# Score matmuls in pairs of PSUM banks, queries' halves first, dense work cut into pieces

## The edit

PSUM becomes three pairs of banks for the scores, the maxima's rows and the transposes of the result (`mrow`, `oT`), one single bank for all dense jobs, and `acc`. One maximum and one exp now work on a pair, 128 x 1024. Within a step: `st` pair, `sm` pair, `st` pair, `sm` pair, the product with V of the step before, then dense pieces. Items go by the half of the queries first, so there are four tiles each of keys and queries, the latter for one half. Queries, keys and mask rows are laid out in DRAM as they will be loaded, with 192 stores, and one load for 64 rows. Dense jobs are cut into pieces of at most 0.9 us by a table of costs and handed out by start and due step. Values have two buffers, and several dense tiles (values, projection) are taken two at a time. During the lead of 13 steps the jobs are the gates and some of the first unit's queries and all its values, instead of the second unit's queries and keys.

```diff
-BANKS = 7
+RING = 3
-SLOTS = 3
+SLOTS = 4
+PIECES = dict(mod=1, rows=1, lnT=1, qk=2, v=2, opT=1, proj=2, fc1=2, fc2=4)
+COST = dict(mod=0.9, rows=0.9, lnT=0.55, qk=0.86, v=0.86, opT=0.6, proj=0.86, fc1=0.86, fc2=0.86)
...
-                plan += [st[0], st[1], *sm[0], *sm[1], st[2], st[3], *sm[2], *sm[3], *extra]
-                if u + i + s > 0:
...
-                    plan.append(("pv", pu, pi, ps))
...
+        plan += [("st", u, i, s, 0), *maxima(ahead, 0), ("st", u, i, s, 1), *maxima(ahead, 1)]
+        if now > 0:
+            before = now - 1
+            plan.append(("pv", before // STEPS, before // KT % ITEMS, before % KT))
+        plan += max_rows(ahead - LAG)
...
+        room = min(room + rate, max(2.0, rate))
...
+            if entries[0][0] and room < entries[0][0] / 2:
+                break
+            cost, events = entries.pop(0)
+            room -= cost
+            plan += events
...
-        banks = [bank(f"bank{i}") for i in range(BANKS)]
+        pair = [bank(f"pair{i}", TILES) for i in range(RING)]
+        one = bank("one")
...
+        def wait_pair(eng, e):
+
+            if turn[e] >= RING:
+                before = ring[turn[e] - RING]
                 if before[0] == "st":
                     eng.wait_ge(exp_done, counts[before])
-                elif before[0] == "smax":
+                elif before[0] == "sm":
                     eng.wait_ge(mx_out, counts[before])
...
+        def wait_bank(eng, e):
+
+            n = jobs[e][0]
+            if n == early:
+                early_jobs_taken(eng)
+            elif n > early:
+                job_taken(eng, job_at[n - 1])
...
+                banks = wait_pair(pe, e)
+                for t in range(TILES):
+                    rows = slice(t * HALF, t * HALF + ROWS)
+                    mm = pe.matmul(banks[:, t, :], ks[g][rows, h, s * P:(s + 1) * P], qs[g][rows, h, :], start=True, stop=True)
+                mm.then_inc(st_full, 1)
...
-                act.activation(prob[:, step % 2, h, :], bank_of(e)[:, :], ACT.Exp).then_inc(exp_done, 1)
+                act.activation(prob[:, step % 2, h * TILES:(h + 1) * TILES, :], pair_of(e)[:, :, :], ACT.Exp).then_inc(exp_done, 1)
...
-                dve.tensor_reduce(mx[:, item(u, i) % 2, h * TQ + qt, kh:kh + 1], bank_of(e)[:, :], AX.X, ALU.max).then_inc(mx_out, 1)
+                dve.tensor_reduce(mx[:, item(u, i) % 2, :, h * TQ + qt, kh], pair_of(e)[:, :, :], AX.X, ALU.max).then_inc(mx_out, 1)
```

More of the change, by code:

```diff
@@ L45 @@
 PARTS = 2
-BLOCKS = (2, 1)
-ROW_MASK = sum(BLOCKS) * HD
+Q_ROWS = (0, 0, 1)
+K_ROWS = (0, 1, 0)
+ROW_MASK = len(Q_ROWS) * HD
 ROW_MAX = ROW_MASK + 1
 ROWS = ROW_MAX + PARTS
-ROW_ONES = 32
+STORES = 16 * len(Q_ROWS) * 2
 TILES = P // HALF
 PAIRS = HG // TILES
-BANKS = 7
+RING = 3
+PRO = 2 * RING + 1
 LAG = 2
@@ L63, with job @@
 ROWV = ("v0", "v1", "proj0", "proj1", "fc2", "gate_msa", "gate_mlp", "gamma", "beta", "ln_g", "ln_b")
+ROWS_KEPT = ("v0", "v1", "proj1")
+ROWS_FIRST = ("proj0", "fc2", "gate_msa", "gate_mlp", "gamma", "beta", "ln_g", "ln_b")
+PIECES = dict(mod=1, rows=1, lnT=1, qk=2, v=2, opT=1, proj=2, fc1=2, fc2=4)
+COST = dict(mod=0.9, rows=0.9, lnT=0.55, qk=0.86, v=0.86, opT=0.6, proj=0.86, fc1=0.86, fc2=0.86)
+GAP = None
+def job(kind, *args):
+    return [(COST[kind], [(kind, *args, p)]) for p in range(PIECES[kind])]
@@ new lines, in jobs_of, with norm, front @@
+def jobs_of(kind, u, many):
+    return [x for j in many for x in job(kind, u, j)]
+def norm(u, k, th):
+    return [(0, [("stats", u, k, th)]), GAP, (0, [("xn", u, k, th), ("bias_in", u, k, th)]), GAP,
+            *job("lnT", u, k, th, 0), *job("lnT", u, k, th, 1), GAP]
+def front(u, th):
+    steps = [*job("opT", u, th, 0), *job("opT", u, th, 1), GAP, *job("proj", u, 2 * th), *job("proj", u, 2 * th + 1)]
+    if u < B:
+        return steps + norm(u, 1, th)
+    return steps + [GAP, (0, [("stats", u, 1, th)]), GAP, *[(0, [("fin", u, t)]) for t in (4 * th, 4 * th + 1)], GAP,
+                    *[(0, [("fin", u, t)]) for t in (4 * th + 2, 4 * th + 3)]]
@@ new lines, in mlp, with tanh, gelu, weave @@
+def mlp(u, tb):
+    f = [job("fc1", u, tb, k) for k in range(4)]
+    def tanh(k):
+        return (0, [("tanh", u, tb, k)])
+    def gelu(k):
+        return (0, [("gelu", u, tb, k)])
+    first = [*f[0], *f[1], tanh(0), GAP, gelu(0), *f[2], tanh(1), GAP, gelu(1), *f[3], tanh(2), GAP, gelu(2), GAP, tanh(3), GAP, gelu(3), GAP]
+    return first, [x for t in range(2) for x in job("fc2", u, tb, t)]
+def weave(main, fill):
+    out, fill = [], list(fill)
+    for x in main:
+        if x is GAP and fill:
+            many = min(2, len(fill))
+            while fill[many - 1] is not GAP and is_job(fill[many - 1][1][0]) and not is_last(fill[many - 1][1][0]):
+                many += 1
+            out += fill[:many]
+            del fill[:many]
+        out.append(x)
+    return out + fill
@@ new lines, in dense @@
+def dense():
+    half = STEPS // 2
+    m = {(u, tb): mlp(u, tb) for u in range(B) for tb in range(TB)}
+    blocks = [(0, 46, [*[x for n in (2, 3) for b in range(B) for x in job("rows", n, b)], (0, [("bias_in", 0, 0, 0), ("bias_in", 0, 0, 1)]),
+                       *weave(norm(1, 0, 0), []), *weave(norm(1, 0, 1), jobs_of("qk", 1, (0, 4, 2, 6))), *jobs_of("qk", 1, (5, 7, 1, 3))])]
+    for u in range(B):
+        p = u * STEPS
+        v = jobs_of("v", u + 1, range(4)) if u == 0 else jobs_of("v", u + 1, (2, 3))
+        blocks += [(p + half + 2, p + STEPS - 4, weave(front(u, 0), v)),
+                   (p + half + 2, p + STEPS, weave(m[u, 0][0], []) + m[u, 0][1] + m[u, 1][0]),
+                   (p + STEPS + 2, p + STEPS + 12, weave(front(u, 1), m[u, 1][1])),
+                   (p + STEPS + 2, p + STEPS + 30, weave(m[u, 2][0], norm(u + 2, 0, 0)) + m[u, 2][1]),
+                   (p + STEPS + 2, p + STEPS + 36, weave(m[u, 3][0], jobs_of("qk", u + 2, (0, 4, 2, 6))) + m[u, 3][1]),
+                   (p + STEPS + 2, p + STEPS + STEPS - LEAD - 7,
+                    weave(norm(u + 2, 0, 1), jobs_of("v", u + 2, (0, 1))) + jobs_of("qk", u + 2, (5, 7, 1, 3)))]
+    p = 2 * STEPS
+    blocks += [(p + half + 2, p + STEPS - 4, weave(front(2, 0), jobs_of("v", 3, (2, 3)))),
+               (p + STEPS + 2, p + STEPS + half, front(2, 1)),
+               (p + STEPS + half + 2, p + 2 * STEPS - 2, front(3, 0))]
+    return blocks
@@ L66, in schedule @@
 def schedule():
     plan = []
[L74 to L106, removed]
@@ L108, in maxima, with add @@
+    def add(kind, *args):
+        plan.extend(e for _, es in job(kind, *args) for e in es)
     def maxima(step, k):
-        u, i, m = step // STEPS, step // KT % ITEMS, 4 * (step % KT) + k
+        u, i, m = step // STEPS, step // KT % ITEMS, 2 * (step % KT) + k
         if u >= UNITS:
             return []
-        return [("smax", u, i, m)] + ([("neg", u, i)] if m == 4 * KT - 1 else [])
+        return [("sm", u, i, m)] + ([("neg", u, i)] if m == 2 * KT - 1 else [])
     def max_rows(step):
@@ L129, in schedule @@
[L129 to L133, removed]
-    for step in range(LEAD):
[L135 to L172, removed]
-                plan += [st[0], st[1], *sm[0], *sm[1], st[2], st[3], *sm[2], *sm[3], *extra]
-                if u + i + s > 0:
-                    n = u * STEPS + i * KT + s - 1
-                    pu, pi, ps = n // STEPS, n // KT % ITEMS, n % KT
-                    plan.append(("pv", pu, pi, ps))
[L179 to L193, removed]
@@ L194, in schedule @@
-    plan += [("pv", u, ITEMS - 1, KT - 1), ("evac", u, ITEMS - 1), ("oT", u, ITEMS - 1)]
-    for steps in end[6:]:
-        plan += steps
-    return plan
+    plan += [("stats", 0, 0, 0), ("silu",), ("stats", 0, 0, 1), ("xn", 0, 0, 0)]
+    add("mod", 0)
+    for cc in range(CC):
+        add("lnT", 0, 0, 0, cc)
+    plan += [("quarter",), ("xn", 0, 0, 1)]
+    add("qk", 0, 0)
+    add("qk", 0, 4)
+    for cc in range(CC):
+        add("lnT", 0, 0, 1, cc)
+    plan.append(("mask",))
+    add("qk", 0, 5)
@@ new lines, in schedule @@
+    plan += [("kload", 0, 0), ("qload", 0, 0), ("kload", 0, 1), ("qload", 0, 1)]
+    add("mod", 1)
+    add("qk", 0, 2)
+    add("qk", 0, 6)
+    add("qk", 0, 7)
+    plan += [("kload", 0, 2), ("qload", 0, 2), ("kload", 0, 3), ("qload", 0, 3)]
+    side = [e for n in range(2) for b in range(B) for _, es in job("rows", n, b) for e in es]
+    side += [e for j in (1, 3) for _, es in job("qk", 0, j) for e in es]
+    side += [e for tp in range(4) for _, es in job("v", 0, tp) for e in es]
+    room = -(-len(side) // LEAD)
@@ new lines, in schedule @@
+    for step in range(LEAD):
+        plan += [*maxima(step, 0), *maxima(step, 1), *side[:room], *max_rows(step - LAG)]
+        del side[:room]
+    assert not side
+    blocks = dense()
+    room, loads = 0.0, []
+    for now in range(ALL):
+        u, i, s = now // STEPS, now // KT % ITEMS, now % KT
+        ahead = now + LEAD
```

(218 more changed lines are left out.)

386 lines of the change are left out of this document (188 added, 198 removed).

## What the kernel has to compute

```python
# layer 0, for each of 2 batch entries
h = modulate(layernorm(x), shift_msa, scale_msa)
q, k, v = split_heads(h @ qkv_w.T + qkv_b)              # 16 heads of 16
attn = softmax(where(mask, q @ k.T * HD ** -0.5, -1e9))  # 1024 x 1024 a head
x = x + gate_msa * ((attn @ v) @ proj_w.T + proj_b)
h = modulate(layernorm(x), shift_mlp, scale_mlp)
x = x + gate_mlp * (gelu(h @ fc1_w.T + fc1_b) @ fc2_w.T + fc2_b)
# layer 1: h = sln(x); att = softmax(q @ k.T) / 16; h1 = att @ v @ Wp.T + bp + x; out = sln(h1) + h1
```

## Where the time went without the edit

| | us | |
|---|---|---|
| median of three runs | 1047.54 | 1042.82 to 1047.95 |
| the profiled execution | 1047.98 | span 1046.0 |
| TensorE matmuls busy | 998.3 | 95% of the span |
| VectorE busy | 809.6 | 77% |
| ScalarE busy | 657.4 | 63% |
| GpSimd busy | 213.9 | 20% |
| maxima on VectorE, 1024 of 128 x 512 | 633.9 | 682 ns each |
| exp on ScalarE, 1024 of 128 x 512 | 528.6 | 608 ns each |
| product with V, 2048 matmul records | 277.9 | 603 ns each |

### Profiler output for the unedited kernel

How to read it: one execution, slowest core, us unless ns; L and a number is a source line. 1 busy time by engine, 2 the same in 40 slices (tenths; PEclk the granted TensorE clock), 3 DMA queues, 4 the chain that set the end, 5 groups by cost and what they waited for, 6 DMA issues and landing times.

```text
span 1046.0 us, 16257 instructions
## 1 busy us (share of the span) xinstructions
PE 998.3 (95%) x5424; PEld 475.2 (45%) x5424; DVE 809.6 (77%) x1539; ACT 657.4 (63%) x1314; POOL 213.9 (20%) x300
## 2 busy tenths in 40 slices
PE   5799999999999999999999999999999999999995
PEld 3544434334455555554344555545533443433432
DVE  4589899999888676676677976676668789999924
ACT  1012587787567676666656586685567566678782
POOL 5551400000004122123500141131143001100012
PEclk9896999999999999999989999999999999999998
DMA  8544360014110300002612003000028030300001
GB/s 283 139 158 123 77 179 2 2 38 89 32 32 1 62 2 2 1 1 77 178 33 63 2 2 61 2 2 1 2 102 182 2 62 22 67 17 2 2 2 40
DMA packets 27348, 56.04 MB, mean 54 GB/s; under 512 B 5649, under 2 KB 12819, under 8 KB 25599
## 3 DMA queue, kind: packets, MB, share of 16 engines
q1 hardware_dynamic: 26558, 53.29, 20.0%
q10 hardware_dynamic: 708, 1.72, 0.5%
HBM read 35.57 MB, written 18.90 MB: 52 GB/s over the span
## 4 chain that ended last, share of the span: by engine, by line
PE 67%; DVE 12%; issue 7%; ACT 5%; POOL 4%; SPq 3%; DMA 2%; POOLq 0%; ACTq 0%; DVEq 0%
PE acc L598 16%; PE bank L564 16%; PE bank L583 10%; DVE mx L896 8%; PE bank L636 6%; PE bank L646 5%; PE bank L544 4%; PE bank L552 3%; ACT prob L708 2%; POOL gi L1095 2%; PE bank L624 1%; PE bank L607 1%; SPq L463 1%; ACT ge L737 1%; DVE xn L855 1%
## 5 line engine op out<-in xcount | busy, mean ns | idle before, releaser
L896 DVE TENSOR_REDUCE mx<-bank 128x1 f32<-128x512 f32 x1024 | 633.9, 682 | 115.5 <-PE bank L564 106.6
L708 ACT ACTIVATE prob<-bank 128x512 f32<-128x512 f32 x1024 | 528.6, 608 | 175.2 <-PE bank L583 175.0
L564 PE MATMUL bank<-ks,qs 49*128 49x512 f32 x1024 | 321.7, 440 | 15.2 <-DMA ks<-mask_rows 6.5
L598 PE MATMUL acc<-prob,va 128*17 128x512 f32 x2048 | 277.9, 603 | 2.4 <-ACT prob L708 2.4
L583 PE MATMUL bank<-qs,ks 51*128 51x512 f32 x1024 | 238.8, 452 | 1.8 <-DMA qs<-mrow 1.3
L583 PEld LDWEIGHTS bank<-qs,ks 51*128 51x128 f32 x1024 | 104.6, 187 | 237.6 <-ACT prob L708 77.7
L564 PEld LDWEIGHTS bank<-ks,qs 49*128 49x128 f32 x1024 | 140.4, 188 | 139.3 <-ACT prob L708 71.0
L1073 POOL TENSOR_SCALAR mpart<-negm 128x16 fp32r<-128x16 f32 x32 | 6.8, 213 | 392.8 <-DVE negm L903 392.8
L598 PEld LDWEIGHTS acc<-prob,va 128*17 128x17 f32 x2048 | 39.6, 95 | 64.3 <-ACT prob L708 39.6
L544 PE MATMUL bank<-hT,wqkv 128*128 128x512 f32 x128 | 63.0, 633 | 3.3 <-ACT hT L681 3.2
L636 PE MATMUL bank<-hT,wfc 128*128 128x256 f32 x256 | 63.8, 392 | 0.0
(11 more groups left out here) (85 smaller groups left out, 616.7 us busy)
## 6 DMA issues: line engine op xcount, KB each, us to landing
q_parts<-parts SPq DMA_DIRECT2D x16, 512.0 KB, 2.7
k_parts<-parts SPq DMA_DIRECT2D x16, 512.0 KB, 2.7
qs<-q_parts SPq DMA_DIRECT2D x64, 128.0 KB
ks<-k_parts SPq DMA_DIRECT2D x32, 256.0 KB
qs<-q_parts SPq DMA_DIRECT2D x64, 64.0 KB
ks<-k_parts SPq DMA_DIRECT2D x32, 128.0 KB
xs<-in_x SPq DMA_DIRECT2D x4, 512.0 KB, 10.9
qs<-mrow SPq DMA_DIRECT2D x128, 4.0 KB
```

The lines of the kernel that those rows point to most:

```text
L564: pe.matmul(wait_bank(pe, e)[:, :], qs[s][rows_, i % 2, h, qt * P:(qt + 1) * P], ks[s][rows_, h, kh * 512:(kh + 1) * 512], start=True, sto ...
L598: mm = pe.matmul(acc[h * CW:h * CW + VW, :], va[:, s, (i // 2) * HG + h, :], prob[:, (n - 1) % 2, h, :], start=(s == 0), stop=(s == KT - 1 ...
L708: act.activation(prob[:, step % 2, h, :], bank_of(e)[:, :], ACT.Exp).then_inc(exp_done, 1)
L896: dve.tensor_reduce(mx[:, item(u, i) % 2, h * TQ + qt, kh:kh + 1], bank_of(e)[:, :], AX.X, ALU.max).then_inc(mx_out, 1)
```

## Measured

Run time went up by 27.0%.

The kernel after takes 1332.74 us, the median of four runs (1315.32 to 1344.39), against 1045.18 us before. The ratio of 1.2696 (95% interval 1.2563 to 1.2829) is that of the three fast runs, 1315.32 to 1334.06 us, since the one of 1344.39 us counts as slow. The profiled execution took 1315.32 us, with a span of 1313.5 us.

What follows compares the result with a forecast made beforehand. The prediction took TensorE's fixed chain, with a late wait for the first exp's bank, as the bound. From 1047.5 us it added 73 (wait), 15 (evictions) and 14 (queries, keys), less 9 (lead): 1140 us, range 1055 to 1200.

Steps and rivals of the forecast that it cites:

- a longer wait of the fourth score pair of a step: Score burst in attention steps: fourth pair waits for the first's doubled exp, 0.3 us more in 243 steps, 73 us.
- dense evictions that the product with V no longer shelters: Product moves ahead of dense work, so fc1's four evictions meet the next burst's first exp: 15 us in all.
- queries and keys that move into the steps: Second unit's queries and keys move from lead into main steps: eight jobs cost about 14 us.
- a shorter lead: Lead, with the second unit's queries and keys moved out: gives back about 9 us.
- the wide instructions take load off engines that don't set the step: VectorE's maxima and ScalarE's exp: instructions halved, but neither engine sets the step; no saving in the sum.
- The rival: Pair's exp frees banks as early, dense work hides queues; burst loses 0.29 us wait: about 985 us; faster given 0.15.

## Afterwards

### Why the prediction had the direction and missed the size

**The main cause is the division of PSUM.** In a step TensorE fills eight banks of scores in one run. The kernel before let them turn through seven banks, shared with the dense jobs; the change gives them six (three pairs) and the dense jobs one. With nothing changed but seven banks to six, the kernel before took 1143.44 us instead of 1044.47, and its usual run of eight score matmuls, the burst, 2.10 us instead of 1.67. With the dense jobs put on a seventh bank of their own as well, it took 1206.47 us, against 1047.08 measured beside it. That is some 160 of the 288 us by the banks alone, with the old order and the old instructions.

**The step that failed is the sum, 1047.5 + 73 + 15 + 14 - 9 = 1140 us:** the time before, a longer wait of the fourth score pair of a step, dense evictions that the product with V no longer shelters, queries and keys that move into the steps, and a shorter lead (the steps of maxima ahead of the first exp). It put the single bank of the dense jobs at nothing and the clock at nothing, without a reason for either, it had the sign of the lead wrong, and it took the lost shelter at less than half its size. Its largest term, the wait of the fourth pair, was the right wait at 73 us instead of about 92. The terms follow one by one.

**That the fourth pair waits for the first one's exp, and longer since that exp is twice as wide: right on the wait, sized too low, and the reason is not the width.** The prediction put 0.3 us a step on it, from an extra 0.26 us for 512 more columns, read off activations of 256 and 512 columns (475 and 606 ns). An exp of 1024 columns took 1025 ns, 419 more than one of 512. The usual burst grew by 0.38 us, from a median of 1.67 to 2.05, which is 92 us in 243 steps where the prediction had 73. The run with six single banks had exps of 512 columns, and its burst was 2.10 us: before, only the eighth matmul waited for the first exp, with six banks the seventh waits for the first exp and the eighth for the second. The prediction spoke of the fourth pair as still waiting, and passed over that the ring had lost a bank.

**That the wide instructions take load off engines that don't set the step: right, and there was hardly any to take.** Four exps of 512 columns ran back to back in 2.06 us, two of 1024 in 1.95. Four maxima of 512 ran in 2.48 us, two wide ones in 2.36 where both pairs were ready. The Trainium skill, in Perfetto Trace Analysis, section Optimizing Scalar/DVE Operations, says that grouping into larger operations can help if the engine is saturated, and that where the engine isn't but causes bubbles on another, breaking instructions up may help. The trace agrees with the first half as far as it goes: ScalarE was busy for 48% of the span, and grouping did not help. The second half no run here bears out, since with the exps narrow and the banks still six the burst was as long.

**That the dense evictions lose the shelter of the product: right, 15 us by the sum, 33 to 50 by measurement.** The product used to run behind the dense work, and ScalarE evicted meanwhile; now the next burst follows at once. Twenty-three bursts that follow an fc1 job lasted over 2.9 us, most about 3.6, since four evictions and often a tanh stood before the exp; in sum they lie some 33 us above the usual burst. With the dense pieces put ahead of the product again, three bursts over 2.9 us were left, and the changed kernel took 1282.4 us instead of 1332.74, though the two profiled executions differ by 32 us only. The sum had counted only the evictions' delay, and at less than the full wait.

**What the sum left out: the single bank of the dense jobs.** The prediction read the ring of pairs and passed over the code that makes each dense job wait for the job before. In the changed kernel TensorE idles 34.7 us between two dense jobs of a step, where it was 0 before. In the old kernel, a bank for the dense jobs alone cost 63 us on top of the loss of one bank; 55 us of them lie in the dense jobs themselves. The granted clock was 0.969 there and 0.980 without that bank, so the clock can have a part in it.

**What the sum left out: the clock.** Before, the granted clock was 0.99 from 100 to 1000 us, with TensorE busy for 98% of that time. In the changed kernel it was 0.94 from the first score matmul for an exp to the end (0.99 before), and in its stretches at about 0.5 eight records of the product take 1.9 us instead of 1.05. About 20 of the 25.7 us by which the product grew lie in such stretches. Were all work in these 1195 us (953 before) in step with the clock, it would have cost 0.06 x 1195 - 0.01 x 953, some 60 us; that is an estimate. Some of the falls come after a stall of TensorE of about 2 us, but the long stalls are not the whole reason: with the dense pieces put ahead of the product, three bursts over 2.9 us were left of 23, and the granted clock was 0.929 against 0.923. With six banks in the old kernel the bursts were as long as in the changed one and the clock stayed at 0.980, with TensorE busy for 93% of the span instead of 76%. What brings the clock down, and its whole price, were not measured by themselves.

**That queries and keys moved into the steps cost 14 us: right way, too low.** The profile's 63.0 us for 32 such jobs would make 15.75 us for eight. The queries and keys in the steps took 51.9 us from start to next start where they took 28.9, 23 more for 32 more matmul records, waits and stretches at the lower clock included.

**That the lead gives back 9 us: wrong way.** The first score matmul for an exp began at 118.43 us instead of 92.73. Of these 25.7 us, 10.4 were there when the first scores for the maxima began, after a wait of 26.52 us for the load of the queries, and the lead from there to the maxima's rows gave back 1.3. The other 16.6 came behind it: the maxima's rows waited 13.7 us in SyncE's queue behind twelve stores of queries, six a job where one was, whose issue took 15.15 us.

**The rival, that the pair's exp frees its banks as early as a single one did, that the spread dense work would hide the queues and that the time falls to 985 us: it did not come.** An exp took 1025 ns instead of 606, and the usual burst grew. With the product moved ahead of the fourth pair the changed kernel took 1248.33 us: the wait for the exp fell from 175.5 to 26.2 us, and a wait for the fourth pair's maximum rose to 66.6.

Of the 288 us, the two steps of the banks, measured in the old kernel, come to some 160, the shelter to 33 to 50 and the start to 26. No run shows that these add up in the changed kernel, and each can hold a part of the clock's price. The other 50 to 70 were not separated: queries and keys that moved into the steps, the clock beyond what those runs hold, and the finer pieces.

### What to carry to other kernels

Count how many PSUM banks one uninterrupted run of matmuls fills, and how long the first of them takes to come free: where the run was longer than the ring, the eviction's latency stood on TensorE's path in every step, with single banks and narrow exps (bursts of 2.10 us) as with pairs and wide ones (2.05). Before pairing banks for wide instructions, look whether the engine that gets them sets the pace, and what narrow ones cost back to back. A bank reserved for other work is a bank taken from the ring, and with one bank each job there waits for the eviction of the last. A change of layout that turns one store into six should be priced at the queue it shares with the transfer that TensorE waits for.

### What the runs showed of the hardware that was not expected

Width saved little on evictions from PSUM: 1.95 us for two exps of 1024 columns against 2.06 for four of 512, and 2.36 for two row maxima of 1024 against 2.48 for four. Advanced Engine Details and Errata in the Trainium skill, section The Read-Write Bubble, advises large tiles, 512 or 1024 elements, to keep the overhead between instructions small; here the step from 512 to 1024 was worth some 5%.

The clock did not follow the length of the regular wait, and not the longest stalls either. Bursts of 2.10 us with a wait in every step left it at 0.980 in the run with six banks, while the changed kernel, with bursts of 2.05 us, had 0.923 in its profiled execution and 0.908 in its run of 1331.41 us. With all but three of its bursts over 2.9 us gone, it still had 0.929.
